# Offset attention beside a mixture of experts: K's far rows by DMA, V's by TensorE, groups of tokens moved to the scores

### What does this kernel compute?

```python
# per layer: x = x + s * g, with xn = layernorm(x); layer 1 (T = 4096 tokens, C = 256, 8 heads of d = 32):
offsets = [0, 1, 2, 4, ..., 2048]                    # 13 of them
pos = arange(s)[:, None] - offsets[None, :]          # earlier tokens, at powers of two
kg, vg = kh[:, :, clip(pos, 0)], vh[:, :, clip(pos, 0)]
sc = einsum('bhsd,bhskd->bhsk', qh, kg) / sqrt(d)    # -inf where pos < 0
tele = einsum('bhsk,bhskd->bhsd', softmax(sc), vg)
s = xn + (tele + conv(v) + linear_attention(q, k, v)) @ Wo
# g = silu(mixture of experts): 32 experts, top 4 of each token
for e in range(32):
    y = y.at[tok[e]].add(swiglu(xn[tok[e]], W1[e], W2[e], W3[e]) * w[e])
g = silu(y + swiglu(xn, Ws1, Ws2, Ws3))
```

### Which lines change?

K's far rows for a head are copied by DMA from SBUF to SBUF into a new buffer `KC` (seven shifts, 3.7 MB), for head 0 on ScalarE's queue and for later heads on GpSimd's, each shift after VectorE has used it for the head before. VectorE multiplies Q with `KC` in one instruction of 1024 columns, where it took two halves from PSUM. Only V is moved on TensorE. The times that `elapsed` assumes for the steps are changed, so that most groups fall on the 13 score steps, at most one on a step. The token rows `xs` have four buffers instead of two and are loaded three groups ahead. The loop of SyncE is unrolled.

```diff
...
@@ -1454,21 +1454,25 @@
     HALF = NJ // 2
     NSLOT = 3
     NPR = 6
+    NXS = 4
     TAIL = 6
     SCALE = float(DH) ** -0.5
 
     def elapsed(t):
 
         h, s = t // STEPS, t % STEPS
-        return 54.0 * h + (2.5 * s if s <= NO else 2.5 * NO + 5.0 + 1.25 * (s - NO))
-
-    START, END = 52.0, elapsed(STEPS * NH - 1)
+        return 37.5 * h + (2.45 * s if s <= NO else 2.45 * NO + 3.0 + 0.2 * (s - NO))
+
+    START, END = 36.0, elapsed(STEPS * NH - 1)
 
     def gates_after(t):
 
         return min(NGR, max(0, 1 + int((elapsed(t) - START) * NGR / (END - START)))) if elapsed(t) >= START else 0
 
-    gate_step = [next(t for t in range(STEPS * NH) if gates_after(t) > g or t == STEPS * NH - 1) for g in range(NGR)]
+    gate_step = []
+    for g in range(NGR):
+        t = next(t for t in range(STEPS * NH) if gates_after(t) > g or t == STEPS * NH - 1)
+        gate_step.append(max(t, gate_step[-1] + 1) if g else t)
 
     hidden_step = [max(gate_step[g] - 3, gate_step[g - 2] + 1 if g >= 2 else 0) for g in range(NGR)]
...
     def half_step(n):
 
         u = n // 2
-        return STEPS * (u // 14) + NO * (u // 7 % 2) + 2 * (u % 7)
-
-    HALVES = 2 * 14 * NH
+        return STEPS * (u // NFAR) + NO + 2 * (u % NFAR)
+
+    NFAR = len(SHIFTS)
+    HALVES = 2 * NFAR * NH
+    REFILL = [1, 2, 3, 4, 5, 0, 6]
 
     with Core(nc) as k:
         PR = [k.sb(f"j_pr{i}", [P, NJ, DH]) for i in range(NPR)]
         prod, acc = k.sb("j_prod", [P, NJ, DH]), k.sb("j_acc", [P, NJ, DH])
-        wrap = [k.sb(f"j_wrap{i}", [P, HALF, DH]) for i in range(2)]
+        wrap = k.sb("j_wrap", [P, HALF, DH])
+        KC = k.sb("j_kc", [P, NFAR, NJ, DH])
...
-        xs = [k.sb(f"j_xs{b}", [P, 2, D]) for b in range(2)]
+        xs = [k.sb(f"j_xs{b}", [P, 2, D]) for b in range(NXS)]
...
+        k_first, k_late = ([k.sem(f"j_k_{n}{i}") for i in range(NFAR)] for n in ("first", "late"))
+        k_used = k.sem("j_k_used")
+
+        def pieces(m):
+
+            whole = (P - m) // 16 * 16
+            return [(lo, hi) for lo, hi in ((0, whole), (whole, P - m)) if hi > lo]
+
+        def copy_far(eng, h, i, arrived):
+            m = 1 << i
+            for lo, hi in pieces(m):
+                eng.dma_start(KC[m + lo:m + hi, i, :, :], K[lo:hi, h, :, :]).then_inc(arrived[i], 16)
+            if h == 0:
+
+                eng.dma_start(KC[0:m, i, :, :], K[P - m:P, h, :, :]).then_inc(arrived[i], 16)
 
...
 
             @block.sync
             def _(sp):
-                def load_tokens(g, b, first):
-                    if not first:
-
-                        sp.wait_ge(tp_ready, g - 1)
-                    sp.dma_start(xs[b][:], xs_dram[bass.ds(g * GT, GT), :].rearrange("(t p) d -> p t d", p=P)
-                                 ).then_inc(x_in[b], 16)
-
-                def load_weights(g, r, first):
-                    b = r % 2
-                    e = sp.value_load(EXP[0:1, bass.ds(g, 1)], min_val=0, max_val=NE - 1)
-                    if first < 2:
+                def load_tokens(g):
+                    if g >= NXS:
+
+                        sp.wait_ge(tp_ready, g - NXS + 1)
+                    sp.dma_start(xs[g % NXS][:], xs_dram[g * GT:(g + 1) * GT, :].rearrange("(t p) d -> p t d", p=P)
+                                 ).then_inc(x_in[g % NXS], 16)
+
+                def load_weights(g):
+                    b, r = g % 2, g % RING
+                    e = sp.value_load(EXP[0:1, g:g + 1], min_val=0, max_val=NE - 1)
+                    if g >= 2:
 
                         sp.wait_ge(h_ready, g - 1)
                     for i, w in enumerate((w1, w3)):
                         sp.dma_start(WA[b][:, i, :, :], w[bass.ds(e, 1)].rearrange("e (k p) n -> p (e k) n", p=P)
                                      ).then_inc(wa_in[b], 16)
-                    if first < 1:
+                    if g >= RING:
 
                         sp.wait_ge(o_ready, g - RING + 1)
                     sp.dma_start(WB[r][:], w2[bass.ds(e, 1)].rearrange("e p n -> p (e n)")).then_inc(wb_in[r], 16)
...
-                load_tokens(0, 0, True)
-                load_tokens(1, 1, True)
-                for g in range(RING):
-                    load_weights(g, g, 2 if g < 2 else 1)
-                    load_tokens(g + 2, g % 2, False)
-                with sp.Fori(1, NGR // RING - 1) as i:
-                    for r in range(RING):
-                        load_weights(RING * i + r, r, 0)
-                        load_tokens(RING * i + r + 2, r % 2, False)
-                for g in range(NGR - RING, NGR):
-                    load_weights(g, g % RING, 0)
-                    if g + 2 < NGR:
-                        load_tokens(g + 2, g % 2, False)
+                for g in range(NXS - 1):
+                    load_tokens(g)
+                for g in range(NGR):
+                    load_weights(g)
+                    if g + NXS - 1 < NGR:
+                        load_tokens(g + NXS - 1)
...
                 def transposes(g):
-                    b = g % 2
-                    pe.wait_ge(x_in[b], 16 * (g // 2) + 16)
+                    b = g % NXS
+                    pe.wait_ge(x_in[b], 16 * (g // NXS) + 16)
...
                     u, hf = n // 2, n % 2
-                    h, src, i = u // 14, (K, V)[u // 7 % 2], u % 7
+                    h, i = u // NFAR, u % NFAR
                     if n >= NSLOT:
                         pe.wait_ge(taken, n - NSLOT + 1)
                         before = n - NSLOT
-                        if before % 14 == 1:
-
-                            pe.wait_ge(wrapped, before // 14 + 1)
-                    pe.matmul(slot[n % NSLOT][:], SH[:, SHIFTS.index(1 << i), :], src[:, h, columns(hf), :],
+                        if before % (2 * NFAR) == 1:
+
+                            pe.wait_ge(wrapped, before // (2 * NFAR) + 1)
+                    pe.matmul(slot[n % NSLOT][:], SH[:, SHIFTS.index(1 << i), :], V[:, h, columns(hf), :],
                               start=True, stop=True).then_inc(moved, 1)
...
-                def keep_wrap(h, which):
-
-                    n = 28 * h + 14 * which + 1
+                def keep_wrap(h):
+
+                    n = 2 * NFAR * h + 1
                     act.wait_ge(taken, n + 1)
-                    act.copy(wrap[which][:], slot[n % NSLOT][:]).then_inc(wrapped, 1)
+                    act.copy(wrap[:], slot[n % NSLOT][:]).then_inc(wrapped, 1)
...
                 act.preload_act_table(ACT.Exp)
+                for i in range(NFAR):
+                    copy_far(act, 0, i, k_first)
                 for t in range(STEPS * NH + TAIL):
                     h, s = (t - 1) // STEPS, (t - 1) % STEPS
-                    if h < NH and s % NO == 0 and t >= 1:
-                        keep_wrap(h, s // NO)
...
                 pool.sem_inc(scattered, 1)
 
                 for h in range(NH):
+                    for i in REFILL if h + 1 < NH else ():
+
+                        pool.wait_ge(k_used, NFAR * h + (i if i else NFAR - 1) + 1)
+                        copy_far(pool, h + 1, i, k_late)
                     for i in range(1, NO):
                         n = NO * h + i
...
-                def back(a, h, which, o):
+                def back(a, h, beyond, o):
 
                     if o == 0:
                         return [(slice(0, NJ), a[:, h, :, :])]
-                    return [(slice(0, o), wrap[which][:, HALF - o:HALF, :]), (slice(o, NJ), a[:, h, 0:NJ - o, :])]
+                    return [(slice(0, o), beyond[:, HALF - o:HALF, :]), (slice(o, NJ), a[:, h, 0:NJ - o, :])]
 
                 by_token = SC[:].rearrange("p s j -> p j s")
                 ve.wait_ge(masked, 1)
@@ -1756,16 +1777,15 @@
                     for pos, o in enumerate(ORDER):
                         s, q = OFFSETS.index(o), Q[:, h, :, :]
                         if o >= NJ:
-                            for hf in range(2):
-                                n = 28 * h + pos + hf
-                                ve.wait_ge(moved, n + 1)
-                                ve.tensor_tensor(prod[:, columns(hf), :], q[:, columns(hf), :], slot[n % NSLOT][:],
-                                                 ALU.mult).then_inc(taken, 1)
-                            ve.wait_ge(taken, 28 * h + pos + 2)
+                            i = s - NEAR
+                            if h:
+                                ve.wait_ge(k_late[i], 16 * len(pieces(1 << i)) * h)
+                            else:
+                                ve.wait_ge(k_first[i], 16 * (len(pieces(1 << i)) + 1))
+                            ve.tensor_tensor(prod[:], q, KC[:, i, :, :], ALU.mult).then_inc(k_used, 1)
+                            ve.wait_ge(k_used, NFAR * h + i + 1)
                         else:
-                            if o == 1:
-                                ve.wait_ge(wrapped, 2 * h + 1)
-                            for js, ks in back(K, h, 0, o):
+                            for js, ks in back(K, h, KC[:, 0, HALF:NJ, :], o):
```

(16 more changed lines are left out.)

### Where does the old version spend its time?

The page is one execution under the profiler, slowest core; times in us unless marked ns, Lnnn a source line. Parts: engine busy times, 40 slices in busy tenths (PEclk is TensorE's granted clock), DMA queues, the critical chain, the costliest instruction groups (busy, mean ns, idle before and its releaser), DMA issues. The chain is left out here.

```text
span 1573.9 us, 23133 instructions
## 1 busy us (share of the span) xinstructions
PE 1097.0 (70%) x6992; PEld 809.7 (51%) x6992; DVE 1186.1 (75%) x2175; ACT 494.6 (31%) x991; POOL 671.1 (43%) x558
## 2 busy tenths in 40 slices
PE   4516556464406987888578988898978898566655
PEld 3415555343303776877136656666656565344444
DVE  6588997864694698877688787777776777477776
ACT  2426666110045442322013332333232333122221
POOL 0032110337800237776652707070706070877774
PEclk9857888566757998999789999999999999788897
DMA  9442222999734004444225564555554555366664
GB/s 342 136 157 109 108 89 103 271 321 308 261 108 135 1 4 141 171 168 150 94 92 166 161 187 141 162 170 173 150 164 140 164 175 169 91 198 196 196 199 132
DMA packets 254749, 251.98 MB, mean 160 GB/s; under 512 B 19520, under 2 KB 239040, under 8 KB 252608
## 3 DMA queue, kind: packets, MB, share of 16 engines
q1 hardware_dynamic: 207008, 182.87, 37.1%
q10 hardware_dynamic: 35360, 34.35, 7.2%
q0 software_dynamic: 12288, 33.57, 6.9%
HBM read 145.60 MB, written 105.12 MB: 159 GB/s over the span
## 5 line engine op out<-in xcount | busy, mean ns | idle before, releaser
L1729 POOL TENSOR_TENSOR j_acc<-j_acc,j_pr 128x1024 f32<-128x1024 f32 x80 | 189.3, 2367 | 19.0 <-DVEq L1801 8.0
L1595 PE MATMUL j_hp<-j_xT,j_wa 128*128 128x256 f32 x768 | 183.7, 382 | 0.0
L1595 PEld LDWEIGHTS j_hp<-j_xT,j_wa 128*128 128x128 f32 x768 | 147.5, 192 | 27.9 <-issue 8.1
L1729 POOL TENSOR_TENSOR j_acc<-j_pr 128x1024 f32<-128x1024 f32 x8 | 18.8, 2350 | 327.1 <-DVEq L1801 327.1
L1902 POOL DMA_INDIRECT m_gt<-slots_out,m_ix x128 | 127.1, 993 | 56.3 <-issue 31.0
L1117 POOL DMA_INDIRECT slots_in<-g_xr,SIDX x108 | 122.2, 1132 | 38.3 <-issue 30.8
L1620 PE MATMUL j_slot<-K,j_sh 128*128 128x512 f32 x224 | 116.1, 637 | 21.8 <-DVE j_prod L1762 12.4
L1770 DVE TENSOR_REDUCE j_sc<-j_prod 128x32 f32<-128x1024 f32 x104 | 127.7, 1228 | 3.6
L1620 PE MATMUL j_slot<-V,j_sh 128*128 128x512 f32 x224 | 113.3, 621 | 21.1 <-DVE j_pr L1793 15.7
L1669 ACT COPY j_ob<-j_op 128x512 f32<-128x512 f32 x96 | 56.3, 587 | 212.7 <-PE j_op L1607 212.6
L595 PE MATMUL c_vtp<-ident,c_v 128*128 128x128 f32 x256 | 47.5, 363 | 105.6 <-DVE c_v L519 105.6
(11 more groups left out here) (309 smaller groups left out, 2529.0 us busy)
## 6 DMA issues: line engine op xcount, KB each, us to landing
slots_in<-zero SPq DMA_DIRECT2D x24, 1024.0 KB, 11.0
j_xs<-slots_in SPq DMA_DIRECT2D x96, 256.0 KB, 3.1
j_wa<-in_L_ffn_W_dram SPq DMA_DIRECT2D x192, 128.0 KB
slots_out<-j_ob ACTq DMA_DIRECT2D x96, 256.0 KB, 2.6
v_powers<-c_v SPq DMA_DIRECT2D x16, 1024.0 KB, 3.9
e_table<-padded_taps SPq DMA_DIRECT2D x32, 512.0 KB, 7.2
e_table<-v_powers SPq DMA_DIRECT2D x32, 512.0 KB, 6.6
j_wb<-in_L_ffn_W_dram SPq DMA_DIRECT2D x96, 128.0 KB, 3.0
```

What stands on the lines that cost most here:

```text
L1595: last = pe.matmul(hp[b][:, i, :], WA[b][:, i, d, :], xT[b][:, d, :], start=(d == 0), stop=(d == KD - 1))
L1729: pool.tensor_tensor(dst, first[:], PR[n % NPR][:], ALU.add).then_inc(folded, 1)
```

### How fast was the old version?

| | us |
|---|---|
| median of 3 runs | 1575.43 |
| lowest, highest | 1574.43, 1579.29 |
| profiled execution: time, span | 1575.7, 1573.9 |
| TensorE busy in the span | 1097.0 (70%) |
| VectorE busy | 1186.1 (75%) |
| ScalarE busy | 494.6 (31%) |
| GpSimd busy | 671.1 (43%) |

### What happened to the run time?

Change in run time: +0.96%.

The changed kernel takes 1591.62 us in the median (1588.82 to 1592.57); the kernel before took 1574.93 us beside it. The ratio is 1.0096, with a 95% interval of 1.0074 to 1.0119: slower by 1%, where 1.7% faster was forecast. The profiled execution has a span of 1589.2 us, against 1573.9.

A forecast was written before the change was run, and what follows sets the result against it. TensorE, in program order, was taken as the limit of the attention-and-experts stage. Scores 45, the rest 26 and a slower product 1 make a head 72 us, not 76; seven heads save 28 us, giving 1548 us, range 1520 to 1585.

The forecast's parts named there:

- What bounds the stage: Stage with attention and experts: TensorE in program order is the limit; K's moves cost it 14.5 us per head.
- The step that failed: Scores of a head: about 12 groups at 3.6 us need 43 us of TensorE, about 45 with small gaps.
- The rest of a head at 26 us: Softmax and weighted sums of a head: VectorE's own chain sets the time, 26 us where they took 31.
- The slower product of Q with a K in SBUF: Scores of a head: this product takes 2.2 us while GpSimd adds, which adds 1 us per head.
- The rival: DMA: weights arrive late, 4.4 us a group, head 79 us, kernel 1596; chance of slower overall 0.18.
- The end of the stage: Head 0 and the last sums stay as they were, since GpSimd closes the stage; no saving counted there.

The follow-up runs named there:

- the third buffer: Changed kernel with three buffers instead of two for transposed tokens, and ScalarE copying them before its other work of the step: 1580.37 us, ratio 1.0029 to the kernel before.

### Why was the prediction wrong?

The forecast was 1548 us; the kernel took 1591.6, against 1574.9 before. The main cause is the new placement of the groups: with the groups put back on their old steps, and K still copied by DMA, the kernel took 1548.3 us.

The forecast added up a head of 72 us: 45 for the scores, 1 for a slower product, 26 for the softmax and the sums. A head took 77.2 us: 48.3 for the scores, with that product, and 28.9 for the rest. So both terms were too small, the scores by 2.3 us and the rest by 2.9. Seven times, these are 16 and 20 of the 43.6 us by which the time was missed; 6.3 are a drain at the end of the stage, and 1.1 a later start of the first softmax. What turned a gain into a loss is the scores: against the kernel before they lost 4.1 us a head, and the rest won 2.8. That the forecast and the kernel with the old placement both say 1548 is luck, since that kernel has other terms: 39.7 us of scores and 32.6 for the rest.

**What bounds the stage.** The prediction said that TensorE, taken in program order, was the limit, and that taking K's shifts off it would shorten a head. That part holds: with K by DMA and the old placement of the groups the time was 0.981 of the time before, and the scores fell from 44.2 to 39.7 us, of which VectorE was busy 38.2.

**The step that failed: a group costs TensorE's own 3.6 us, so 12 of them beside the scores need 43 us, "about 45 with small gaps".** This priced the groups by TensorE's busy time. In the trace each took 4.5 us in the second half of the scores, with TensorE working 3.2 of them, and the scores lasted 48.3 us, where they had been 44.2. (The new schedule puts 10 or 11 groups on a head's score steps, not 12, which hid part of the error.) The placement alone, in the kernel before, made 1576.9 us into 1658.7; beside the copies it made 1548.3 into 1591.6. Beside the copies it is slow for two reasons, close together:

- The groups close a ring. The copy of transposed tokens waits for the hidden products of two groups earlier and stands behind the silu on ScalarE; the next transposes wait for that copy; outputs and hidden products stand behind the transposes on TensorE. Between 880 and 1320 us of the span, TensorE waited ahead of the transposes for that copy for 66.7 us after the change, for 21.2 before it, and for 32.7 with the copies and the old placement. The trace of the kernel before already had the sign: over the whole kernel that wait was 26.1 us, the largest ahead of the transposes.
- The copies of K, 3.1 MB a head, flow in the same stretch as weights and rows (DMA share 0.78 to 0.81 in three of the stretches of scores, where it was 0.52 to 0.60 before), and the weights come late.

Taken away alone, the ring gave 11 us (1580.4) and the copies 18 (1573.9, of which 6.3 are the drain). With both away the kernel took 1515.3 us, a head 67.8 and its scores 40.9, of which VectorE was busy 39.8. So either limit alone holds the scores near 47 us, and each hid the other. Single heads show the same: nothing is copied beside the last head's scores, and they took 40.2 us with the ring opened but 48.1 with it closed. Leaving out the loads of the weights as well changed nothing (1515.0), so the groups' loads alone fit, even crowded. That it is the weights that are late follows from the waits (43.7 us ahead of the hidden products with the ring opened and the copies there, 5.4 without the copies). That they are late through the shared transfer engines, and not through some other effect of GpSimd's issuing, is likely and not shown: no run separated the two.

**The rest of a head at 26 us.** The prediction took the softmax and the sums together from 31 to 26 us; they went from 31.7 to 28.9. The direction was right, the term too small: even with ring and copies gone the rest was 26.9. After the change VectorE's own instructions there were 21.7 us, and it waited 2.5 for ScalarE's exponentials, 2.1 between its own products, and 1.4 for the shifted V. The last is 0.3 with ring and copies gone; why the copies lengthen it was not looked into.

**The slower product of Q with a K in SBUF.** One microsecond a head was set aside. The 56 products with the copied K took 1480 ns in the mean. Against the 1219 of an undisturbed one that is (1480 - 1219) x 56 / 8 = 1.8 us a head; against the two half products from PSUM that they replace, 2 x 683 ns, it is 0.8. Right in kind and in size.

**The rival.** The way to slower was late weights, 4.4 us a group and 1596 us. Late weights were one of the two limits, so it was half right. That the time and the period came near it is luck: the 4.5 us are those of the ring, and the scores still take 47.7 us with the copies left out, when no wait for weights is left. The ring was not on the list at all. It also counted 3.7 MB a head for the copies, which are 3.1.

**The end of the stage.** The prediction said that head 0 and the last sums stay. The sums did; but GpSimd's drain behind them grew from 4.1 to 10.4 us, and all engines wait for it.

### What carries over to other kernels?

Before moving work into a denser stretch, follow one item of it round its buffers (who must finish before the next may start, in the order of each engine's list) and add the latencies; busy time divided by the number of items is only the floor, here 3.2 us against a period of 4.5. When removing one suspected limit gives much less than it should, look at which wait took its place and remove both: here 11 and 18 us apart, 76 together. And test the parts of a bundle alone: without the new placement the change gains some 29 us, and the whole bundle loses 15.

### What did the runs show of the hardware?

GpSimd's drain at the end of a block took 10377 ns in all three profiled kernels in which it had issued the 77 copies of K (after the change, with the third buffer, with the old placement), and 4076 or 4077 ns in the five without them, each time from the last sum's start; after the change that sum itself takes 2337 ns. So having issued these 77 copies from GpSimd cost 6.3 us at the block's end, though the last of them had landed long before: between 1374 and 1386 us the DMA engines moved nothing. The number of copies was not varied.

A VectorE product with both inputs in SBUF was slowed while GpSimd added. The timeline of VectorE after the change, at the start of a head's scores, and then past GpSimd's last addition (1069.67 to 1072.8 us):

```profile
1060.67 3.35 DVE L1785 TENSOR_TENSOR j_prod<-Q,j_kc 128x1024 f32<-128x1024 f32 x1
1064.05 1.23 DVE L1790 TENSOR_REDUCE j_sc<-j_prod 128x32 f32<-128x1024 f32 x1
1065.31 2.00 DVE L1789 TENSOR_TENSOR j_prod<-Q,K 128x1024 f32<-128x1024 f32 x1
...
1075.73 1.22 DVE L1785 TENSOR_TENSOR j_prod<-Q,j_kc 128x1024 f32<-128x1024 f32 x1
```

The same product takes 3.35 us and 1.22; the reduction, with one input, keeps its 1.23 beside the additions, and a product with one input in PSUM its 0.69. Of the 56 products with the copied K, 33 ran beside no addition and took 1.22 us each. The copies are not the cause: with them left out the mean of the 56 was 1530 ns, against 1480. GpSimd pays too: the addition at 1069.67 us took 3.15 us, where one alone takes 2.34. The Trainium skill, "VectorE: DVE Perf Modes", section "Two Vector instructions with no wait between them", says in passing that the second SBUF read interface of VectorE is shared with GpSimd; the trace agrees in that only the instruction with two SBUF inputs is slowed.

After the change the copies of 448 KB took 5.1 us in the median from issue to landing. The Trainium skill, "DMA: Bandwidth & Descriptors", section "Anatomy of one DMA — SWDGE (gpsimd) path", gives about 2.0 us plus the bytes over 436,000 per us; by that figure I estimate 3.1 us for one alone. Beside the groups' transfers here the measurement is 2 us above that, and no run has such a copy by itself.
